# Front of a two-layer kernel: block mask on two engines, token statistics on ScalarE, other warm-up counts

## The chip, the cores and the metric

One Trainium2 chip, 8 cores, one launch. Each core computes 128 of the 1,024 token rows and shares nothing with the others while it runs. The metric is the device time of the slowest core in microseconds (us). Every core runs the same program on other tokens.

## The reference

`x` has 2 streams of 512 tokens by 512 features. Four residual steps follow one another, each `x = x + layernorm(f(layernorm(x)))`, with these four `f`:

```python
w_masked = weight * (mask.reshape(nb, 32, kb, 32).sum((1, 3)) > 0)   # as 32 x 32 blocks
f0 = x @ w_masked.T
f1 = (silu(x @ w_gate.T + b_gate) * (x @ w_up.T + b_up)) @ w_down.T + b_down      # 1376 inner features
f2 = attention over the 512 tokens of the stream (head size 128), then @ Wo + bo
f3 = a gated network as f1 on x / 128, its inner and outer results truncated to int8
```

The change lies in the norm ahead of `f0`, in `f0` ("mix"), and in the norm behind it and the one ahead of `f1` ("in1").

## The kernel before, in words

Each core holds all four tiles of 128 tokens of its stream (tile 0 is its own), since attention needs keys and values of all; layers 0 and 1 are done for four tiles, layer 3 for the own one. The five engines run five instruction lists written out by hand, each in its own order, tied by counting semaphores. Nothing is reordered: an instruction that waits holds all behind it on its engine. float32 matmuls are made of three passes over split operands: a high part (a cast on ACT), and a low part (the value less its high part: a subtraction on DVE or POOL, lines 431, 441, 448, 831, 851, 859, 876).

SP issues the loads in the order: x tiles 0 and 1 (L383), four mask chunks (L388), four chunks of the mix weights (L390), x tiles 2 and 3, and then group after group of the gate and up weights (512 KB each, `load_gu`, L371) and the down weights (256 KB, L376). Mask, mix weights and masked weights lie in the four slots of `raw_gu` that the gate weights use next, so the load of gate group 0 waits until mask chunks 0 and 1 are applied, that of group 1 until chunks 2 and 3 are, and so on.

The front in its order:
- DVE takes the mean of x tiles 0 and 1 (`centre`: bn_stats L761, bn_aggr L764, the negated mean L783), ACT subtracts it (`norm_in`, L585), PE transposes the tile by four matmuls (L1182), ACT copies the transposed tile to its high part (`xT_high`, L529) and DVE makes the low part (L859). The in0 norm is not divided by its deviation; that is put into the epsilon of the norm behind mix (`eps_mix`, L904), which needs the variance of the in0 tile.
- DVE sums each mask chunk in blocks (L865), PE adds them across partitions (`spread_blocks`, L1193), DVE compares with zero (`keep_blocks`, L871), POOL multiplies all four weight chunks by the result (`mask_chunk`, L469), ACT makes the high parts (`mix_high`, L596), DVE the low parts (`mix_low`, L876).
- PE does the mix product of tiles 0 and 1 chunk by chunk (L1210, L1217), transposes tiles 2 and 3 and does their product (`mix_tokens_high` L1227, `mix_tokens_low` L1233). Between, `keep_warm` issues matmuls on zeros (L1188) by the counts of line 29.
- Of the mix result DVE takes bn statistics tile by tile, POOL the root (`root`, L425: variance plus epsilon to the power -0.5), DVE adds the residual (L799) and takes the statistics of in1, POOL their root, DVE makes a shift (L789), ACT applies scale and shift (L585), PE transposes. POOL has the low parts of gate groups 0 and 1 behind the roots in its list.
- Then the first gated network starts: `gate_up` (L1171, L1172, L1175) and `down` (L1163 to L1165). Its first three units work on tiles 0 and 1 alone. Between `gate_up(2)` and `down(1)` PE transposes in1 tiles 2 and 3; until then their mix result must have been normed, added and normed again on DVE, POOL and ACT, between the units' own `silu` (L553), `product` (L914), `g_high` (L563) and `product_low` (L923).

```python
            norm_in("in0", 2, T_IN0)        # ACT, before
            norm_in("in0", 3, T_IN0)
            xT_high(T_IN0, 2, ring[:, 2])
            xT_high(T_IN0, 3, ring[:, 3])
            gu_high(0)
            gu_high(1)
            norm_in("in1", 0, T_IN1)
            d_high(0)
            xT_high(T_IN1, 0, acc[:, 0])
            norm_in("in1", 1, T_IN1)
            d_high(1)
            xT_high(T_IN1, 1, acc[:, 1])
            act.wait_ge(bias_loaded, 32)
            silu(0)
```

## Time and profile before

| | us |
|---|---|
| median of 3 runs | 178.9 (177.89 to 179.86) |
| the profiled execution | 179.4 |
| its span, slowest core (core 7) | 177.2 |
| its span, fastest core (core 4) | 173.9 |
| PE, DVE, ACT, POOL busy in the span of core 7 | 160.5, 127.0, 88.7, 61.5 |

The profile page is of core 7, the slowest. A span runs from a core's first to its last instruction; what the measured time has beyond it (179.4 less 177.2) lies around the program. A row of the timeline gives start, duration (both in us), engine, line, operation, output<-input, shapes and count; several like instructions are merged into one row with a count. In brackets stands how long the engine stood idle before the row and on what. Durations overlap by some 0.1 us where instructions follow one another, as each is counted to its last write.

### The profile page before, as it was taken

To read this page: it belongs to the slowest core of one execution; us is meant where nothing else is said; L and a number is where in the kernel's file an instruction comes from. 1 tells how busy PE (TensorE), PEld (TensorE's weight loads), DVE (VectorE), ACT (ScalarE), POOL (GpSimd) and SP (SyncE) were. 2 spreads that over 40 slices of the span, in tenths; PEclk is the share of its full clock that TensorE was granted. 3 is DMA by queue.
4 is the path that set the end of the run, shared out by engine and by line. 5 is a ranking of instruction groups with operands and counts; after the bars stand their busy time and mean duration, and the time that the engine had idled before them with its cause. 6 is when DMAs were issued, how large, how long until landed. Compare 5 with 4: busy or idle time off the path is not lost.

```text
span 177.2 us, 2894 instructions; the slowest of 8 cores (173.9 to 177.2 us)
## 1 busy us (share of the span) xinstructions
PE 160.5 (91%) x1017; PEld 139.0 (78%) x1017; DVE 127.0 (72%) x256; ACT 88.7 (50%) x157; POOL 61.5 (35%) x66
## 2 busy tenths in 40 slices
PE   7736999999999999999999999999999999999720
PEld 7634776999999888888888999998799878778620
DVE  0845579785977547357977767287898898999783
ACT  3604456546655743365393435223667975642611
POOL 2027039781344649053652445122221711000001
PEclk9996599999999999999999999999999999999985
DMA  5986895354066401999979552400000252000001
GB/s 164 186 179 212 258 293 160 118 173 108 12 227 191 178 0 12 271 273 288 303 277 204 197 171 84 120 4 0 2 0 0 40 203 59 4 0 0 0 0 59
DMA packets 9518, 22.28 MB, mean 126 GB/s; under 512 B 1568, under 2 KB 1952, under 8 KB 9504
## 3 DMA queue, kind: packets, MB, share of 16 engines
q1 hardware_dynamic: 9360, 22.04, 42.3%
q8 instruction: 8, 0.13, 0.3%
q10 hardware_dynamic: 144, 0.07, 0.2%
q14 instruction: 6, 0.05, 0.1%
HBM read 21.84 MB, written 0.26 MB: 125 GB/s over the span
## 4 chain that ended last, share of the span: by engine, by line
PE 67%; issue 16%; DMA 6%; DVE 4%; ACT 2%; SPq 2%; POOL 1%; POOLq 0%; DVEq 0%
PE ring L1175 13%; PE ring L1172 13%; PE ring L1171 12%; DMA raw_gu<-w_mix_dram 6%; PE acc L1163 5%; PE acc L1164 5%; PE acc L1165 5%; PE acc L1210 3%; PE acc L1182 2%; PE acc L1227 2%; PE acc L1217 1%; DVE stats L761 1%; SPq L388 1%; ACT y L585 1%; PE acc L1175 1%
## 5 line engine op out<-in xcount | busy, mean ns | idle before, releaser
L431 POOL TENSOR_TENSOR wgu_lo<-raw_gu,wgu_hi 128x512 fp32r<-128x512 f32 x18 | 29.3, 1631 | 35.9 <-ACT wgu_hi L535 35.9
L1172 PE MATMUL ring<-xT_hi,wgu_lo 128*128 128x256 f32 (+1 forms) x120 | 35.6, 318 | 0.0
L1171 PE MATMUL ring<-xT_hi,wgu_hi 128*128 128x256 f32 (+1 forms) x120 | 35.6, 318 | 0.0
L425 POOL TENSOR_TENSOR rstd<-var_eps,minus_half 128x1 f32<-128x1 f32 x19 | 10.8, 570 | 55.6 <-DVE var_eps L768 55.5
L1171 PEld LDWEIGHTS ring<-xT_hi,wgu_hi 128*128 128x128 f32 x120 | 22.8, 190 | 2.1 <-ACT xT_hi L529 0.2
L1172 PEld LDWEIGHTS ring<-xT_hi,wgu_lo 128*128 128x128 f32 x120 | 22.8, 190 | 1.9
L535 ACT CAST wgu_hi<-raw_gu 128x1024 fp32r<-128x1024 f32 x21 | 21.8, 1046 | 3.6 <-DMA raw_gu<-ffn_gu_dram 3.6
L1175 PE MATMUL ring<-xT_lo,wgu_hi 128*128 128x256 f32 (+1 forms) x120 | 23.5, 318 | 0.0
L831 DVE TENSOR_TENSOR wgu_lo<-raw_gu,wgu_hi 128x512 fp32r<-128x512 f32 x18 | 16.7, 930 | 9.2 <-ACT wgu_hi L535 9.2
L563 ACT CAST g_hi<-prod 128x256 fp32r<-128x256 f32 (+2 forms) x17 | 8.0, 470 | 30.5 <-DVE prod L914 30.5
L851 DVE TENSOR_TENSOR wd_lo<-raw_d,wd_hi 128x512 fp32r<-128x512 f32 x16 | 21.2, 1329 | 0.6 <-ACT wd_hi L540 0.6
L1175 PEld LDWEIGHTS ring<-xT_lo,wgu_hi 128*128 128x128 f32 x120 | 18.5, 191 | 1.6
L1163 PE MATMUL acc<-wd_hi,g_hi 128*128 128x512 f32 x40 | 15.8, 396 | 0.0
L1164 PE MATMUL acc<-wd_lo,g_hi 128*128 128x512 f32 x40 | 15.7, 392 | 0.0
L1165 PE MATMUL acc<-wd_hi,g_lo 128*128 128x512 f32 x40 | 15.6, 389 | 0.0
L914 DVE SCALAR_TENSOR_TENSOR prod<-ring,bu,sil 128x256 f32<-128x256 f32 (+1 forms) x17 | 9.5, 557 | 7.7 <-issue 4.2
L553 ACT ACTIVATE sil<-ring,bg 128x256 f32<-128x256 f32 (+1 forms) x17 | 9.1, 537 | 10.8 <-PE ring L1175 10.8
L923 DVE TENSOR_TENSOR g_lo<-prod,g_hi 128x256 fp32r<-128x256 f32 (+2 forms) x17 | 8.7, 512 | 7.2 <-ACT g_hi L563 7.2
L761 DVE BATCH_NORM_STATS2 stats<-x 128x6 f32<-128x512 f32 x12 | 8.2, 686 | 4.3 <-DMA x<-x_in_dram 4.3
L540 ACT CAST wd_hi<-raw_d 128x512 fp32r<-128x512 f32 x18 | 11.0, 614 | 0.7 <-DMA raw_d<-ffn_d_dram 0.7
L1401 PE MATMUL ring<-wgu_hi,xT_hi 128*128 128x512 f32 (+1 forms) x24 | 9.1, 383 | 0.0
L761 DVE BATCH_NORM_STATS2 stats<-acc 128x6 f32<-128x512 f32 x9 | 6.2, 692 | 3.9 <-PE acc L1217 2.9
(206 smaller groups left out, 341.2 us busy)
## 6 DMA issues: line engine op xcount, KB each, us to landing
raw_gu<-ffn_gu_dram SPq DMA_DIRECT2D x22, 512.0 KB, 5.0
raw_d<-ffn_d_dram SPq DMA_DIRECT2D x22, 256.0 KB, 5.4
x<-x_in_dram SPq DMA_DIRECT2D x4, 256.0 KB, 5.7
raw_gu<-mask_dram SPq DMA_DIRECT2D x4, 256.0 KB, 5.3
raw_gu<-w_mix_dram SPq DMA_DIRECT2D x4, 256.0 KB, 10.2
raw_gu<-w_qkv_dram SPq DMA_DIRECT2D x1, 768.0 KB, 5.1
bo<-b_o_dram SPq DMA_DIRECT2D x1, 256.0 KB, 3.8
raw_gu<-w_o_dram SPq DMA_DIRECT2D x1, 256.0 KB, 5.7
```

Of the source, the lines that this page charges most:

```text
L431: G.tensor_tensor(lo[:, 0].rearrange("p k m -> p (k m)"), raw_gu[:, r, 0:KC * P], f32(hi[:, 0].rearrange("p k m -> p (k m)")), ALU.subtrac ...
L535: S.copy(gu_parts(g)[0].rearrange("p a k m -> p (a k m)"), raw_gu[:, r]).then_inc(gu_hi_ready, 1)
L540: S.copy(down_parts(g)[0], raw_d[:, g % NR]).then_inc(d_hi_ready, 1)
L761: V.bn_stats(stats[:, e], src).then_inc(stats_done, 1)
L831: V.tensor_tensor(lo[:, 1].rearrange("p k m -> p (k m)"), raw_gu[:, r, KC * P:], f32(hi[:, 1].rearrange("p k m -> p (k m)")), ALU.subtract ...
L851: V.tensor_tensor(lo, raw_d[:, g % NR], f32(hi), ALU.subtract).then_inc(d_lo_ready, 1)
L1163: nc.tensor.matmul(dst, w_hi, m_hi, start=first, stop=False)
L1164: nc.tensor.matmul(dst, w_hi, m_lo, start=False, stop=False)
L1165: ins = nc.tensor.matmul(dst, w_lo, m_hi, start=False, stop=last)
L1171: nc.tensor.matmul(dst, w[0], m[0], start=start and q == 0, stop=False)
L1172: nc.tensor.matmul(dst, w[late], m[1 - late], start=False, stop=False)
L1175: ins = nc.tensor.matmul(dst, w[1 - late], m[late], start=False, stop=stop and q == len(terms) - 1)
```

## The change

The text of the change is "Front: two engines mask, ACT takes statistics of tiles 2 and 3, first gate weights' parts between the roots, squares last, second tile's norm on VectorE". What it does:
- Mask chunks 0 and 2 are multiplied on POOL, 1 and 3 on DVE, each with its own semaphore. On DVE the order becomes: low parts of x tiles 0 and 1, block sums of chunks 0 to 2, keep 0, block sum 3, keep 1, and then mix low 0, mask 1, mix low 1, mask 3, mix low 2, mix low 3.
- DVE no longer takes bn statistics of in0 tiles 2 and 3. ACT sums the tile with an accumulating Identity (`sum_x`), scales the sum to minus the mean, and adds it (`centre_x`); later it squares the centred tile with an accumulating Square (`square_x`). DVE makes `eps_mix` of tiles 2 and 3 from that, and waits for it ahead of the statistics of mix tile 2.
- The cast of gate group 0 on ACT (`gu_high(0)`) moves from behind the transposes' copies of tiles 2 and 3 to between `centre_x(2)` and `sum_x(3)`. POOL has its gate low part between the two mix roots, its up part between the two in1 roots, and waits for the in1 tiles 0 and 1 before those of group 1.
- The in1 norm of tile 1 is applied by DVE in one instruction and no longer by a shift on DVE and an activation on ACT. Both squares stand behind `d_high(1)` and ahead of `silu(0)` on ACT.
- The matmuls on zeros: 8, 32, 26 and 20 of them instead of four times 12. The mix product of tiles 0 and 1 goes tile by tile for its end, so that tile 0 ends before tile 1.

```diff
--- before.py
+++ after.py
@@ -26,7 +26,7 @@
...
-WARM_UP, WARM_START, WARM_IN1, WARM_PROB, WARM_NORMS, WARM_FFN1 = 40, 12, 10, 8, 42, 4
+WARM_UP, WARM_T, WARM_SUMS, WARM_KEEP, WARM_MASK, WARM_IN1, WARM_PROB, WARM_NORMS, WARM_FFN1 = 40, 8, 32, 26, 20, 10, 8, 42, 4
@@ -64,13 +64,13 @@
...
-NORMS = ([("in0", t) for t in range(TT)]
+NORMS = ([("in0", t) for t in range(2)]
          + [norm for t0, t1 in HALVES for name in ("mix", "in1") for norm in ((name, t0), (name, t1 - 1))]
...
-SCALED = [*(("in0", t) for t in range(TT)), *(("in1", t) for t in range(TT)), ("in2", 0), ("in2", 1), ("in2", 2)]
+SCALED = [("in0", 0), ("in0", 1), ("in1", 0), ("in1", 2), ("in1", 3), ("in2", 0), ("in2", 1), ("in2", 2)]
@@ -98,7 +98,7 @@
...
-    return e + 1 - TT
+    return e + 1 - 2
@@ -187,6 +187,9 @@
...
         eps_mix = sb("eps_mix", [P, TT])
+        x_sum = sb("x_sum", [P, 2])
+        x_shift = sb("x_shift", [P, 2])
+        x_square = sb("x_square", [P, 2])
         eps_total = sb("eps_total", [P, 1])
@@ -220,11 +223,13 @@
...
             "in_shift_ready neg_mean_ready mean_own_ready att_centred silu1_scale_ready")
-        eps_mix_ready = sem("eps_mix_ready")
+        eps_mix_ready, x_sum_ready, x_shift_ready, x_square_ready = sems(
+            "eps_mix_ready x_sum_ready x_shift_ready x_square_ready")
         y_ready, transposed, xT_hi_ready, xT_lo_ready = sems("y_ready transposed xT_hi_ready xT_lo_ready")
         acc_ready, z_ready, x_updated = sems("acc_ready z_ready x_updated")
-        blk_summed, blk_spread, keep_ready, masked, mix_hi_ready = sems(
-            "blk_summed blk_spread keep_ready masked mix_hi_ready")
+        blk_summed, blk_spread, keep_ready, mix_hi_ready = sems(
+            "blk_summed blk_spread keep_ready mix_hi_ready")
+        masked = [sem(f"masked{k}") for k in range(KC)]
         mix_lo_ready = [sem(f"mix_lo_ready{k}") for k in range(KC)]
@@ -356,7 +361,8 @@
...
                 if g < 2:
-                    sp.wait_ge(masked, 2 * g + 2)
+                    sp.wait_ge(masked[2 * g], 1)
+                    sp.wait_ge(masked[2 * g + 1], 1)
                 elif g < NR:
@@ -468,7 +474,7 @@
...
                                 stage[:, k].rearrange("p (b c) -> p b c", c=BLK),
-                                keep[:, k].unsqueeze(2).broadcast_to([P, D // BLK, BLK]), ALU.mult).then_inc(masked, 1)
+                                keep[:, k].unsqueeze(2).broadcast_to([P, D // BLK, BLK]), ALU.mult).then_inc(masked[k], 1)
@@ -483,14 +489,15 @@
...
                 G.memset(ones_blk[b * BLK:(b + 1) * BLK, b * BLK:(b + 1) * BLK], 1.0).then_inc(ones_set, 1)
-            for k in range(KC):
-                mask_chunk(k)
+            mask_chunk(0)
+            mask_chunk(2)
             root("mix", 0)
+            gate_low(0)
             root("mix", 1)
-            gate_low(0)
             root("in1", 0)
...
             root("in1", 1)
+            pool.wait_ge(y_ready, T_IN1 + 2)
             gate_low(1)
@@ -592,8 +599,28 @@
...
             def mix_high(k):
-                act.wait_ge(masked, k + 1)
+                act.wait_ge(masked[k], 1)
                 S.copy(chunk(wide_hi, k), masked_w[:, k]).then_inc(mix_hi_ready, 1)
+            def sum_x(t):
+                act.wait_ge(x_loaded[t], 16)
+                S.activation(y[:, t], x[:, t], ACT.Identity, accum_out=x_sum[:, t - 2:t - 1]).then_inc(x_sum_ready, 1)
+                act.wait_ge(x_sum_ready, t - 1)
+                S.activation(x_shift[:, t - 2:t - 1], x_sum[:, t - 2:t - 1], ACT.Identity,
+                             scale=-1.0 / D).then_inc(x_shift_ready, 1)
+            def centre_x(t):
+                act.wait_ge(x_shift_ready, t - 1)
+                act.wait_ge(y_ready, T_IN0 + t)
+                S.activation(y[:, t], x[:, t], ACT.Identity, bias=x_shift[:, t - 2:t - 1]).then_inc(y_ready, 1)
+            def square_x(t):
+                act.wait_ge(y_ready, T_IN0 + t + 1)
+                S.activation(sil[:, t - 2], y[:, t], ACT.Square,
+                             accum_out=x_square[:, t - 2:t - 1]).then_inc(x_square_ready, 1)
@@ -601,19 +628,23 @@
...
                 mix_high(k)
-            norm_in("in0", 2, T_IN0)
-            norm_in("in0", 3, T_IN0)
+            sum_x(2)
+            centre_x(2)
+            gu_high(0)
+            sum_x(3)
+            centre_x(3)
             xT_high(T_IN0, 2, ring[:, 2])
             xT_high(T_IN0, 3, ring[:, 3])
-            gu_high(0)
             gu_high(1)
...
             xT_high(T_IN1, 0, acc[:, 0])
-            norm_in("in1", 1, T_IN1)
+            xT_high(T_IN1, 1, acc[:, 1])
             d_high(1)
-            xT_high(T_IN1, 1, acc[:, 1])
+            square_x(2)
+            square_x(3)
             act.wait_ge(bias_loaded, 32)
+            act.wait_ge(x_square_ready, 2)
             silu(0)
@@ -809,7 +840,7 @@
...
                 if name == "mix":
-                    dve.wait_ge(eps_mix_ready, 1)
+                    dve.wait_ge(eps_mix_ready, 1 + t // 2)
                 norm(name, t, acc[:, t], meanwhile, eps_mix[:, t:t + 1] if name == "mix" else EPS)
@@ -865,6 +896,14 @@
...
+            def mask_chunk(k):
+                dve.wait_ge(keep_ready, k // 2 + 1)
+                dve.wait_ge(mix_loaded[k], 16)
+                V.tensor_tensor(masked_w[:, k].rearrange("p (b c) -> p b c", c=BLK),
+                                stage[:, k].rearrange("p (b c) -> p b c", c=BLK),
+                                keep[:, k].unsqueeze(2).broadcast_to([P, D // BLK, BLK]), ALU.mult).then_inc(masked[k], 1)
             def keep_blocks(h):
@@ -886,22 +925,23 @@
...
             centre(1)
-            for h in range(2):
-                for k in range(*HALVES[h]):
-                    sum_blocks(k)
+            xT_low(T_IN0, 0, ring[:, 0])
+            xT_low(T_IN0, 1, ring[:, 1])
+            sum_blocks(0)
+            sum_blocks(1)
+            sum_blocks(2)
             keep_blocks(0)
-            xT_low(T_IN0, 0, ring[:, 0])
+            sum_blocks(3)
+            dve.wait_ge(aggr_done, 2)
+            e = NORM["in0", 0]
+            V.tensor_scalar(eps_mix[:, 0:2], mv[:, e:e + 2, 1], EPS, EPS, ALU.add, ALU.mult).then_inc(eps_mix_ready, 1)
             keep_blocks(1)
-            xT_low(T_IN0, 1, ring[:, 1])
             mix_low(0)
+            mask_chunk(1)
             mix_low(1)
-            centre(2)
+            mask_chunk(3)
             mix_low(2)
-            centre(3)
             mix_low(3)
-            dve.wait_ge(aggr_done, TT)
-            e = NORM["in0", 0]
-            V.tensor_scalar(eps_mix[:], mv[:, e:e + TT, 1], EPS, EPS, ALU.add, ALU.mult).then_inc(eps_mix_ready, 1)
@@ -936,11 +976,13 @@
...
             xT_low(T_IN0, 2, ring[:, 2])
-            in_shift("in1", 1)
+            norm_in("in1", 1, T_IN1)
             xT_low(T_IN0, 3, ring[:, 3])
...
             xT_low(T_IN1, 1, acc[:, 1])
+            dve.wait_ge(x_square_ready, 2)
+            V.tensor_scalar(eps_mix[:, 2:4], x_square[:], EPS / D, EPS * EPS, ALU.mult, ALU.add).then_inc(eps_mix_ready, 1)
             result_norm("mix", A_MIX, 2)
@@ -1201,23 +1243,21 @@
...
-            def mix_chunk_high(k):
+            def mix_chunk_high(k, t):
                 pe.wait_ge(mix_hi_ready, k + 1)
-                for t in range(2):
-                    wait_xT(T_IN0, t + 1)
-                    for x_part in (xT_hi, xT_lo):
-                        nc.tensor.matmul(acc[:, t], x_part[:, k, tok(t)], chunk(wide_hi, k),
-                                         start=k == 0 and x_part is xT_hi, stop=False)
-            def mix_chunk_low(k):
+                wait_xT(T_IN0, t + 1)
+                for x_part in (xT_hi, xT_lo):
+                    nc.tensor.matmul(acc[:, t], x_part[:, k, tok(t)], chunk(wide_hi, k),
+                                     start=k == 0 and x_part is xT_hi, stop=False)
+            def mix_chunk_low(k, t):
                 pe.wait_ge(mix_lo_ready[k], 1)
-                for t in range(2):
-                    ins = nc.tensor.matmul(acc[:, t], xT_hi[:, k, tok(t)], chunk(wide_lo, k), start=False,
-                                           stop=k == KC - 1)
-                    if k == KC - 1:
-                        ins.then_inc(acc_ready, 1)
+                ins = nc.tensor.matmul(acc[:, t], xT_hi[:, k, tok(t)], chunk(wide_lo, k), start=False,
+                                       stop=k == KC - 1)
+                if k == KC - 1:
+                    ins.then_inc(acc_ready, 1)
@@ -1270,22 +1310,28 @@
...
             transpose_tile(T_IN0, 0, ring[:, 0])
-            keep_warm(WARM_START, ring[:, 2])
+            keep_warm(WARM_T, ring[:, 2])
             transpose_tile(T_IN0, 1, ring[:, 1])
-            keep_warm(WARM_START, ring[:, 2])
+            keep_warm(WARM_SUMS, ring[:, 2])
             pe.wait_ge(ones_set, 1 + P // BLK)
             spread_blocks(0)
-            keep_warm(WARM_START, ring[:, 2])
+            keep_warm(WARM_KEEP, ring[:, 2])
             spread_blocks(1)
-            keep_warm(WARM_START, ring[:, 2])
-            mix_chunk_high(0)
-            mix_chunk_high(1)
-            mix_chunk_low(0)
-            mix_chunk_high(2)
-            mix_chunk_low(1)
-            mix_chunk_high(3)
-            mix_chunk_low(2)
-            mix_chunk_low(3)
+            keep_warm(WARM_MASK, ring[:, 2])
+            for t in range(2):
+                mix_chunk_high(0, t)
+            for t in range(2):
+                mix_chunk_low(0, t)
+            for t in range(2):
+                mix_chunk_high(1, t)
+            for t in range(2):
+                mix_chunk_low(1, t)
+            for t in range(2):
+                mix_chunk_high(2, t)
+            for t in range(2):
+                mix_chunk_high(3, t)
+                mix_chunk_low(2, t)
+                mix_chunk_low(3, t)
             transpose_tile(T_IN0, 2, ring[:, 2])
...
```

## Rows read from the trace of the kernel before

**Rows 1.** Spans and granted clock of the cores.

```profile
core 1: 174.5 us, clock 0.988
...
core 4: 173.9 us, clock 0.987
...
core 7: 177.2 us, clock 0.965
```

**Rows 2.** Timeline of PE, core 7; last, a step of its chain (start, us, what).

```profile
23.31 1.03 PE L1182 MATMUL ring<-ident,y 128*128 128x128 f32 x8
24.68 0.47 PE L1227 MATMUL acc<-wide_hi,xT_hi 128*128 128x512 f32 x1 [0.33 <-ACT xT_hi L529]
...
32.55 0.30 PE L1171 MATMUL ring<-xT_hi,wgu_hi 128*128 128x256 f32 x1
...
42.60 1.23 PE L1182 MATMUL acc<-ident,y 128*128 128x128 f32 x8
...
30.26 0.82 ACT y L585
```

**Rows 3.** Windows of cores 7 and 0: five busy times, granted clock, DMA share, GB/s.

```profile
15.00:20.00 5.00, 4.25 (x11) 3.00 (x10) 3.65 (x9) 2.75 (x5) 2.98 (x3) 0.50 0.67 216
...
10.00:15.00 5.00, 3.83 (x30) 3.81 (x31) 4.55 (x9) 0.97 (x2) 2.35 (x3) 0.66 1.02 257
```

**Rows 4.** Timelines of PE, idle before block matmuls: core 7, core 6, core 4.

```profile
12.07 0.41 PE L1193 MATMUL acc<-blk_rows,ones_blk 128*128 128x32 f32 x2 [2.52 <-DVE blk_rows L865]
...
10.64 0.38 PE L1193 MATMUL acc<-blk_rows,ones_blk 128*128 128x32 f32 x2 [2.04 <-DVE blk_rows L865]
...
9.95 0.38 PE L1193 MATMUL acc<-blk_rows,ones_blk 128*128 128x32 f32 x2 [1.11 <-DVE blk_rows L865]
```

**Rows 5.** Timeline of ACT, core 7, from the last mix weight chunk on.

```profile
18.02 0.62 ACT L596 CAST wide_hi<-raw_gu 128x512 fp32r<-128x512 f32 x1 [0.84 <-POOL raw_gu L469]
18.54 0.72 ACT L585 ACTIVATE y<-x,neg_mr 128x512 f32<-128x512 f32 x1
...
24.91 2.02 ACT L535 CAST wgu_hi<-raw_gu 128x1024 fp32r<-128x1024 f32 x2
...
31.82 0.59 ACT L529 CAST xT_hi<-acc 128x512 fp32r<-128x512 f32 x1 [0.24 <-PE acc L1182]
34.27 0.48 ACT L553 ACTIVATE sil<-ring,bg 128x256 f32<-128x256 f32 x1 [1.86 <-PE ring L1175]
```

**Rows 6.** Timeline of ACT, core 7: table load, smallest activation, accumulator read.

```profile
1.17 1.28 ACT L590 ACT_TABLE_LOAD   x1 [1.17 <-PEq L1507]
2.46 0.20 ACT L590 ACTIVATE act_scratch<-minus_half 128x1 f32<-128x1 f32 x1
...
137.69 0.19 ACT L682 ACTIVATION_READ_ACCUMULATOR prob<-acc,neg_max 128x1 f32 x1
```

**Rows 7.** Gate group 0, core 7: its issue, and the time to landing.

```profile
15.55 0.33 SPq L371 DMA_DIRECT2D raw_gu<-ffn_gu_dram  x1
...
DMA to landing us min/median/max: 4.6/4.6/4.6
```

**Rows 8.** Timelines of mask and mix low parts: core 7, then three of core 4.

```profile
14.26 3.72 POOL L469 TENSOR_TENSOR raw_gu<-raw_gu,keep 128x512 f32<-128x512 f32 x3 [1.02 <-DMA raw_gu<-w_mix_dram]
...
12.08 4.97 POOL L469 TENSOR_TENSOR raw_gu<-raw_gu,keep 128x512 f32<-128x512 f32 x4 [10.22 <-DVE keep L871]
...
13.81 2.33 DVE L876 TENSOR_TENSOR wide_lo<-raw_gu,wide_hi 128x512 fp32r<-128x512 f32 x2 [1.24 <-ACT wide_hi L596]
17.07 0.68 DVE L876 TENSOR_TENSOR wide_lo<-raw_gu,wide_hi 128x512 fp32r<-128x512 f32 x1
```

**Rows 9.** Timeline of DVE, core 7: mix tile 2, in1 tile 3, a norm on DVE.

```profile
33.05 0.69 DVE L761 BATCH_NORM_STATS2 stats<-acc 128x6 f32<-128x512 f32 x1
...
42.05 0.21 DVE L789 TENSOR_SCALAR neg_mr<-mv,rstd 128x1 f32<-128x1 f32 x1 [0.66 <-POOL rstd L425]
...
131.37 0.55 DVE L776 TENSOR_SCALAR y<-x,mv,rstd 128x512 f32<-128x512 f32 x1
```

## The prediction, made before the changed kernel was run

> **What bounds the kernel now.** I read the page first: the span is 177.2 us, PE is busy for 160.5 of it, and the chain that ended last gives PE 67%. The change touches only the front, so the next view is the spans by core [rows 1]. The eight cores run one program and differ by 3.3 us, and the slow ones have the lower granted clock. Then the timeline of PE, for where a core stands at fixed points [rows 2]: on core 7 the product of tiles 2 and 3 (L1227) starts at 24.68, the first `gate_up` at 32.55 (I call this point G), and the in1 transposes of tiles 2 and 3 at 42.60. The same transposes start between 39.80 and 42.60 on the cores, and span less this start is 134.6 to 134.8 on those that I compared (core 7: 177.2 - 42.6 = 134.6; core 1: 174.5 - 39.8 = 134.7). So behind this point all cores cost the same, and the measured time is the latest of eight fronts, plus 134.6, plus the 2.2 us that the profiled execution (179.4) has around its span.
>
> Why is core 7 late? The windows view has its clock at 0.50 over 15 to 20 us [rows 3], the lower level of 1.2 GHz, while it does the mix product. Before the fall PE stood idle for 2.52 us for the block sums [rows 4]. The timelines of the cores give a clean split: five cores have such an idle time of 2.04 (core 6) to 2.57 us, and the clock fell on all five; cores 1, 2 and 4 have at most 1.11 there, and it did not fall. One fall is worth 3.4 us at the lower level on core 0 (0.66 over 5 us is 3.4 us at a half) and twice that on cores 3, 6 and 7.
>
> **The change, part by part, on core 7.**
>
> *Zeros.* The new counts put 32 zero matmuls where 12 stood, and DVE's block sums no longer hold up the first spread. 12 take 0.83 us at full clock, so 32 take some 1.8 and end at about 9.6; the spread follows at 10.4, so the idle time falls from 2.5 to under 1.4 us. By the split of [rows 4] the early fall goes. That is the gain. Bounds: nothing if it falls all the same; the full 2.8 us between cores 7 and 1 if all else stayed.
>
> *Masks.* DVE takes chunk 1 when it has landed, at about 14.2 where POOL began [rows 8]. Then follow in a row: mask 1 0.68, high part 0.62, low part 0.68, mask 3 0.60, high part 0.62, and four hand-overs of 0.04. This ends at 17.6, where the last high part ended at 18.64 [rows 5]. A DVE instruction on two SBUF operands is 0.68 alone; on core 4 two of them that met a running POOL one took 2.33, so the second waited some 0.9 [rows 8]. With masks on both engines at once I add 0.4 (0 to 1.0). The Trainium skill (GPSIMD Engine Reference, Key points) has the two engines share their SBUF interfaces, with contention when DVE has two SBUF inputs; the row just read agrees.
>
> *Statistics on ACT.* An activation of 128x512 is 0.72, the read of an accumulator adds 0.1 net of overlap, the tiny activation 0.20 [rows 5, 6], each waiting for the one before it (0.05). So `sum_x` and `centre_x` cost 0.82 + 0.25 + 0.77, 1.84 us a tile, and 3.7 for both, where before ACT had only 1.4 and DVE the rest beside it. Behind it queues everything on ACT. Tile 2 is done at 19.4 (19.8 with the contention).
>
> *The cast of gate group 0.* It stands now between the tiles. Its weights landed at 15.55 + 4.6 = 20.15 [rows 7], behind x tile 3 on the same queues, and an issue half a microsecond earlier moves that little (I take 20.15; 19.4 at best). So ACT waits for a DMA ahead of tile 3, which it did not before. Cast 0.98 (half of the 2.02 for two, less overlap), `sum_x` 0.82, small step 0.25, `centre_x` 0.77: tile 3 is ready at 22.95. The copy of transposed tile 2 follows, 0.55, and with the 0.14 of issue L1227 starts at 23.65. Before it was 24.68 under the low clock; on the undisturbed core 1 it was 21.90, so there this is a loss of 1.7.
>
> *The stretch to G.* It was 32.55 - 24.68 = 7.87. The second in1 tile came late: PE waited for 0.82 of ACT work [rows 2] and 0.44 of DVE's shift. With the norm of tile 1 in one DVE instruction of 0.55 [rows 9], the gate parts on POOL between the roots (1.3 us each, on a path with more than 1 us to spare, since PE now starts later than its mix results) I take off 0.76: 7.1. Bounds 6.9 and 7.9. G comes to 30.75, 1.8 earlier on core 7, and 0.9 later than the 29.8 or so of core 1.
>
> *Squares.* The last copy on ACT (L529) started at G - 0.73 and silu(0) at G + 1.72 after 1.86 idle [rows 5]. Now `d_high(1)` and two squares of 0.82 stand behind that copy: they end at G + 2.0. They fit in ACT's idle time, but DVE waits for them ahead of mix tile 2, whose statistics started at G + 0.5 [rows 9] and now start at G + 2.1. Behind it stand on DVE both mix norms, a residual, product(0), and the chain to in1 tile 3, which ends at 42.05 + 0.21 on DVE and 0.8 later on ACT, at 43.1, just when PE wants it: its eight transposes take 1.23 [rows 2], where the eight at 23.31 took 1.03. There is no slack to hide 1.6 us. Some of it is caught where the chain waited for PE's units and for POOL (0.66 before L789 alone), so I take 1.1 for PE (0.3 to 1.6).
>
> *A new idle time.* PE ends the product of tiles 0 and 1 at about 19.8, transposes tile 2 until 20.2, and then waits for tile 3 until 22.95: 2.7 us, 1.6 to 2.3 on the cores where the parts landed earlier or the masks met. There are no zeros in this place. By the split of [rows 4] the clock falls again, now in the product of tiles 2 and 3, which is bound by PE. One fall of 3.4 us at half rate costs 1.7 us, two in a row 3.4.
>
> *Sum.* 177.2 - 1.8 (G) + 1.1 (squares) + 1.7 (clock) = 178.2, and with 2.2 around it 180.4 us. A core whose group 0 lands as late and whose masks meet is at most 0.5 worse. Against the median of 178.9 this is +0.8%; what can be told from no change here is about 1%.
>
> *Table.* Square is not in the trace. If the table in use has it, a square costs as Identity does. If not, two loads of 1.28 [rows 6] stand ahead of silu(0). The Trainium skill (ScalarE: Activation LUTs, Table sets) names relu, copy, identity and abs as in every set, and Square is not among those it names. By that rule the squares end 1.28 later, the silu 2.56.
>
> **Rivals.**
> 1. *The clock holds in the new idle time* (PE's busy stretches on both sides are longer than before the old fall; against: five of five falls behind 2.04 us and more). 180.4 - 1.7 = 178.7: the early gain is paid out to ACT's lateness and the squares. Chance 0.30.
> 2. *Faster: ACT is not late.* The weights of group 0 land before ACT wants them, as on core 4, where they were issued at 14.2 and landed at 17.4; L1227 then starts near 22.8 on every core, the clock holds, and the squares cost 0.3: 178.7 - 0.85 - 0.8 = 177.0. It decides if PE waits less than 1.5 us for tile 3. Against it: even without a wait for the DMA ACT needs 1.84 + 0.98 + 1.84 behind 17.6. Chance 0.17.
> 3. *Two falls in a row on the latest core*, as on cores 3, 6 and 7: 180.4 + 1.7 = 182.1. Chance 0.13.
> 4. *Square needs its own table.* The chain of tile 3 starts 1.28 later and silu(0) 2.56 later: 181.7 to 182.5. Chance 0.04.
> 5. *The zeros do not hold the clock early*, so the change does not do what it is for: G as late as before or later, 181 to 183. Chance 0.04.
>
> **How the numbers follow.** The forecast has 0.32. The range reaches from 177.4 (rival 2 without its last part) to 182.3 (rival 3 with the bounds of the squares); the forecast's own range is 179.5 to 181.4. Faster by over 1% (below 177.1): half of rival 2 and what I may have missed, 0.17. Slower by over 1% (above 180.7): rivals 3, 4, 5 and some 0.4 of the forecast, 0.36. Within 1%: 0.47.
>
> **What would show it.** Right: no idle time over 1.5 us ahead of L1193 and clock 1.00 until 20 us on nearly all cores; PE idle for 2 to 2.7 us between the transposes of tiles 2 and 3, ended by ACT; the cast of group 0 waiting for its DMA on most cores; a clock of about a half for 3.4 us starting between 22 and 25 on several; DVE idle for 1.3 to 1.6 us ahead of the statistics of mix tile 2. Wrong: tile 3 ready before 21.5, a granted clock of 1.00 all through, fronts under 40.5 on all eight cores, or a square that takes another time than 0.72.

## The result, and the profile after

The changed kernel took 181.3 us (median of 4 executions, 180.09 to 182.91) where the kernel before took 178.6; the ratio is 1.014, 95% interval 1.009 to 1.020. So it is slower, by about 1.4%; the interval reaches from just under 1% to 2%. The forecast was 180.4, with 177.4 to 182.3 as its range. The profiled execution is the longest of the four, 182.91. In a few executions of any kernel the cores of a die run at a lower clock and the time is over 186 us; the figures from spans below leave these out.

First the spans of its cores, against [rows 1].

```profile
core 0: 176.5 us, clock 0.992
...
core 5: 180.8 us, clock 0.971
```

Seven cores lie between 175.6 and 177.1, at a clock of 0.986 to 0.992; one is 3.7 us above the next. There are two results in one number, then: what all cores pay, and what the latest core pays on top. Core 0 stands for the first, core 5 for the second. (G, as in the prediction, is the start of the first `gate_up` matmul, L1213 in the changed kernel.) The timeline of PE, core 0, and as the last row core 5, against [rows 2, 4]:

```profile
11.54 0.38 PE L1235 MATMUL acc<-blk_rows,ones_blk 128*128 128x32 f32 x2 [0.34 <-DVE blk_rows L896]
...
21.00 0.60 PE L1224 MATMUL ring<-ident,y 128*128 128x128 f32 x4
22.92 0.66 PE L1224 MATMUL ring<-ident,y 128*128 128x128 f32 x4 [1.33 <-ACT y L617]
23.48 0.47 PE L1267 MATMUL acc<-wide_hi,xT_hi 128*128 128x512 f32 x1
...
30.51 0.29 PE L1213 MATMUL ring<-xT_hi,wgu_hi 128*128 128x256 f32 x1
...
36.88 0.50 PE L1205 MATMUL acc<-wd_hi,g_hi 128*128 128x512 f32 x1 [0.44 <-DVE g_lo L963]
...
41.23 0.60 PE L1224 MATMUL acc<-ident,y 128*128 128x128 f32 x4
42.54 0.66 PE L1224 MATMUL acc<-ident,y 128*128 128x128 f32 x4 [0.71 <-ACT y L592]
...
24.41 1.11 PE L1224 MATMUL ring<-ident,y 128*128 128x128 f32 x4 [3.73 <-ACT y L617]
```

The idle time before the block sums has gone from 2.51 to 0.34 us on core 0 (0.34 to 1.69 on the eight). PE now stands before tile 3 instead: 1.33 us on core 0, 3.73 on core 5. And what was one row of eight transposes at 42.60 is now two of four, 1.31 us apart, because ACT's norm of tile 3 comes late.

ACT, core 0 (first rows: last mix chunk to the cast of group 0; then the squares), and core 5 (last two rows), against [rows 5]:

```profile
18.08 0.62 ACT L603 CAST wide_hi<-raw_gu 128x512 fp32r<-128x512 f32 x1 [0.84 <-DVE raw_gu L903]
18.61 0.63 ACT L608 ACTIVATE y<-x 128x512 f32<-128x512 f32 x1
19.14 0.19 ACT L608 ACTIVATION_READ_ACCUMULATOR y<-x 128x1 f32 x1
19.36 0.20 ACT L610 ACTIVATE x_shift<-x_sum 128x1 f32<-128x1 f32 x1
19.59 0.72 ACT L617 ACTIVATE y<-x,x_shift 128x512 f32<-128x512 f32 x1
20.23 1.03 ACT L542 CAST wgu_hi<-raw_gu 128x1024 fp32r<-128x1024 f32 x1
...
30.77 0.63 ACT L622 ACTIVATE sil<-y 128x512 f32<-128x512 f32 x1
31.30 0.19 ACT L622 ACTIVATION_READ_ACCUMULATOR sil<-y 128x1 f32 x1
31.40 0.62 ACT L622 ACTIVATE sil<-y 128x512 f32<-128x512 f32 x1
31.92 0.19 ACT L622 ACTIVATION_READ_ACCUMULATOR sil<-y 128x1 f32 x1
32.23 0.47 ACT L560 ACTIVATE sil<-ring,bg 128x256 f32<-128x256 f32 x1
...
21.70 1.04 ACT L542 CAST wgu_hi<-raw_gu 128x1024 fp32r<-128x1024 f32 x1 [2.29 <-DMA raw_gu<-ffn_gu_dram]
...
23.64 0.72 ACT L617 ACTIVATE y<-x,x_shift 128x512 f32<-128x512 f32 x1
```

On core 5 the cast of group 0 waited 2.29 us for its DMA, with tile 3's sum, shift and centring queued behind it; on core 0 it waited for nothing, on the six others 0.2 us at most. The transfer was not issued late on core 5 (15.26, between 15.09 and 16.43 on the eight cores). It took longer: 6.4 us from issue to landing there, 3.2 to 4.3 on the seven others. What held it up is not shown. Core 5, then core 0:

```profile
DMA to landing us min/median/max: 6.4/6.4/6.4
...
DMA to landing us min/median/max: 3.2/3.2/3.2
```

What the wait did to core 5 is in its windows, against [rows 3]: the clock is at the lower level, 1.2 GHz, all through 25 to 30 us, while PE is busy without a pause.

```profile
20.00:25.00 5.00, 1.26 (x9) 0.94 (x7) 3.52 (x11) 3.07 (x6) 2.73 (x4) 0.86 0.96 272
25.00:30.00 5.00, 5.00 (x14) 3.96 (x13) 3.19 (x8) 2.75 (x4) 3.38 (x5) 0.50 0.82 304
```

DVE, core 0: low parts and masks in a row, and its wait for the squares, against [rows 8, 9].

```profile
12.65 0.88 DVE L937 TENSOR_SCALAR eps_mix<-mv 128x2 f32<-128x2 f32 x1
...
14.20 1.27 DVE L915 TENSOR_TENSOR wide_lo<-raw_gu,wide_hi 128x512 fp32r<-128x512 f32 x1 [0.40 <-ACT wide_hi L603]
15.39 0.68 DVE L903 TENSOR_TENSOR raw_gu<-raw_gu,keep 128x512 f32<-128x512 f32 x1
16.75 0.69 DVE L915 TENSOR_TENSOR wide_lo<-raw_gu,wide_hi 128x512 fp32r<-128x512 f32 x1 [0.68 <-ACT wide_hi L603]
17.36 0.68 DVE L903 TENSOR_TENSOR raw_gu<-raw_gu,keep 128x512 f32<-128x512 f32 x1
...
32.14 0.17 DVE L985 TENSOR_SCALAR eps_mix<-x_square 128x2 f32<-128x2 f32 x1 [1.06 <-ACT sil L622]
32.41 0.70 DVE L792 BATCH_NORM_STATS2 stats<-acc 128x6 f32<-128x512 f32 x1
```

Mask 3 (the second L903) stands in DVE's order behind low part 1, which waits 0.68 for ACT, which waited for mask 1. Mask 1 in turn stood behind low part 0, which waited for ACT's copy of POOL's mask 0 and then took 1.27 us.

### The profile page after: what moved, and what is told of

Read it like the earlier page. It is cut to its first block, busy times and chain, and to the rows that moved or that the text cites. A ratio compares the mean times of both kernels' runs of the same rounds, so it can differ in the third digit from the quotient of the medians.

```text
span 180.8 us, 2977 instructions; the slowest of 8 cores (175.6 to 180.8 us)
## 1 busy us (share of the span) xinstructions
PE 163.1 (90%) x1055; PEld 142.1 (79%) x1055; DVE 127.9 (71%) x253; ACT 91.0 (50%) x166; POOL 58.4 (32%) x64
## 4 chain that ended last, share of the span: by engine, by line
PE 57%; issue 16%; DVE 9%; DMA 8%; ACT 4%; POOL 2%; SPq 1%; POOLq 0%; DVEq 0%
PE ring L1217 11%; PE ring L1214 11%; PE ring L1213 11%; PE acc L1205 5%; PE acc L1206 5%; PE acc L1207 5%; DMA raw_gu<-w_mix_dram 5%; DMA raw_gu<-ffn_gu_dram 4%; PE acc L1267 3%; DVE stats L792 3%; PE acc L1224 2%; POOL rstd L431 1%; SPq L394 1%; ACT y L592 1%; PE acc L1217 1%
## 5 line engine op out<-in xcount | busy, mean ns | idle before, releaser
L1213 PE MATMUL ring<-xT_hi,wgu_hi 128*128 128x256 f32 (+1 forms) x120 | 35.6, 318 | 0.0
L1213 PEld LDWEIGHTS ring<-xT_hi,wgu_hi 128*128 128x128 f32 x120 | 22.8, 190 | 2.1 <-ACT xT_hi L536 0.2
L862 DVE TENSOR_TENSOR wgu_lo<-raw_gu,wgu_hi 128x512 fp32r<-128x512 f32 x18 | 17.8, 991 | 8.6 <-ACT wgu_hi L542 8.6
L882 DVE TENSOR_TENSOR wd_lo<-raw_d,wd_hi 128x512 fp32r<-128x512 f32 x16 | 20.7, 1301 | 0.0
L1205 PE MATMUL acc<-wd_hi,g_hi 128*128 128x512 f32 x40 | 15.9, 399 | 0.5 <-DVE g_lo L963 0.5
L1230 PE MATMUL ring<-idle 128*128 128x128 bf16 x150 | 9.7, 219 | 0.0
L792 DVE BATCH_NORM_STATS2 stats<-x 128x6 f32<-128x512 f32 x10 | 6.9, 688 | 3.9 <-DMA x<-x_in_dram 3.9
L1230 PEld LDWEIGHTS ring<-idle 128*128 128x128 bf16 x150 | 8.9, 99 | 0.6 <-issue 0.5
```

The lines of the kernel that those rows point to most:

```text
L862: V.tensor_tensor(lo[:, 1].rearrange("p k m -> p (k m)"), raw_gu[:, r, KC * P:], f32(hi[:, 1].rearrange("p k m -> p (k m)")), ALU.subtract ...
L882: V.tensor_tensor(lo, raw_d[:, g % NR], f32(hi), ALU.subtract).then_inc(d_lo_ready, 1)
L1205: nc.tensor.matmul(dst, w_hi, m_hi, start=first, stop=False)
L1213: nc.tensor.matmul(dst, w[0], m[0], start=start and q == 0, stop=False)
L1230: nc.tensor.matmul(dst[:, 0:P], idle[:], idle[:], start=True, stop=True)
```

## The experiments

Every kernel from e1 to e12 was timed beside the kernel before. To part the two results named above, I worked out figures from the spans of every execution: "typical" is the median of the eight spans, "latest" is the longest less that median, and "outside" is the measured time less the longest span. Each is a mean over n executions. The kernel before lies at 174.6 to 174.8, 1.4 to 1.9 and 2.2 in the four sessions. The standard error of a typical figure is about 0.1 us (0.2 for the changed kernel), that of a latest one 0.1 to 0.4 (0.7 for the changed kernel, which has only four).

```
kernel                                  median us    ratio (95%)             typical  latest  outside  n
before                                  178.3-178.7                          174.7    +1.6    2.2      103
changed kernel                          181.30       1.0143 (1.0088-1.0197)  176.25   +3.0    2.2      4
e1  changed, cast behind tile 3         180.44       1.0089 (1.0052-1.0126)  176.19   +1.2    2.5      6
e2  changed, squares early              179.19       1.0027 (0.9994-1.0060)  175.16   +1.6    2.5      12
e3  changed, zeros between tiles 2, 3   179.56       1.0074 (1.0045-1.0104)  176.42   +0.9    2.2      12
e5  e2 and e3                           178.71       1.0009 (0.9979-1.0039)  175.24   +1.1    2.2      12
e6  changed, statistics on DVE          179.25       1.0034 (1.0007-1.0060)  175.92   +1.3    2.2      12
e9  changed, masks on POOL              179.19       1.0039 (1.0010-1.0068)  176.00   +1.1    2.2      11
e10 e9, e2 and e3                       177.39       0.9940 (0.9913-0.9968)  174.81   +0.9    1.9      12
e12 changed, old counts of zeros        180.05       1.0102 (1.0058-1.0147)  176.25   +1.9    2.2      6
e4  before, new counts of zeros         178.04       0.9988 (0.9952-1.0025)  174.32   +1.3    2.6      12
e7  e4 and DVE norm of in1 tile 1       176.85       0.9915 (0.9878-0.9951)  173.84   +1.1    2.2      11
e8  e4 and masks on two engines         179.47       1.0058 (1.0027-1.0089)  176.21   +1.4    2.1      12
e11 before, DVE norm of in1 tile 1      177.64       0.9959 (0.9930-0.9988)  174.39   +1.5    1.8      12
```

(The median of e1 is that of all eight executions; of the six used for the spans it is 179.88.)

Two things must be read from this table before the experiments. The first is that "latest" of the changed kernel is poorly known. Its four values are 1.2, 2.2, 4.2 and 4.4. e2, which leaves everything up to the product of tiles 2 and 3 as it is, has 1.6 over twelve; the sixteen together have 1.9, with five at 2.8 or more. The kernel before has 1.7 over 103, with six at 2.8 or more. So what is shown of the loss is the typical core's 1.55 us. The other 1.4 us, of the latest core, shrink to 0.3 over the sixteen, which is within their error. Where it is said below that the latest core gains, it is against this 3.0.

The second is that "outside" is not the same for all kernels: 1.8 (e11) to 2.6 (e4), where the kernel before has 2.2 in every session. It lies around the program, has no cause in any trace kept here, and is as large as some of the effects looked for.

**e1, the cast of group 0 moved back.**

```diff
             centre_x(2)
-            gu_high(0)
             sum_x(3)
...
             xT_high(T_IN0, 3, ring[:, 3])
+            gu_high(0)
...
             root("mix", 0)
-            gate_low(0)
             root("mix", 1)
+            gate_low(0)
```

> The changed kernel with the cast of gate group 0 on ACT back behind the copies of tiles 2 and 3, and its low part on POOL back behind both mix roots. Theory A (the loss is ACT waiting for the load of group 0 and casting it ahead of tile 3, with the clock falling behind the idle time that this opens on PE, plus the squares): PE's idle time ahead of the transpose of tile 3 falls from 1.3 to 1.6 us (3.7 us on core 5) to 0.3 to 0.6 us, no core's clock falls in the front, L1267 starts 1 us earlier on ordinary cores; the slowest span is 175.0 to 176.3 us and the time 177.5 to 178.7 us, about that of the kernel before. Theory B (the loss lies in the two mask engines meeting and in the statistics on ACT as such): spans fall by less than 0.3 us, time 180.5 to 181.5 us.

The front half of A came: tile 3's product starts at 22.21 on core 0 instead of 23.48, PE waits 0.36 before tile 3, and the figure of the latest core falls by 1.8 us. But the typical core gains nothing, and the size of A was missed: 180.44, or 179.88, lies above its range, between the two. Nor did the clock hold on all cores: core 4, whose masks came late, fell for 3.4 us in the first product, behind an idle time of 1.48 us, and is the latest at 178.0. Timelines of DVE and POOL, core 0:

```profile
25.80 0.21 DVE L820 TENSOR_SCALAR neg_mr<-mv,rstd 128x1 f32<-128x1 f32 x1 [1.14 <-POOL rstd L431]
...
23.95 1.31 POOL L437 TENSOR_TENSOR wgu_lo<-raw_gu,wgu_hi 128x512 fp32r<-128x512 f32 x1 [1.11 <-ACT wgu_hi L542]
25.20 0.56 POOL L431 TENSOR_TENSOR rstd<-var_eps,minus_half 128x1 f32<-128x1 f32 x1
```

The later cast makes POOL's gate part late (1.11), it stands ahead of the root of in1 tile 0, and DVE waits 1.14 for that root (0.72 to 1.26 on the eight cores). The wait only changed its place.

**e2, the squares ahead of the in1 copies on ACT.**

```diff
+            square_x(2)
+            square_x(3)
             xT_high(T_IN1, 0, acc[:, 0])
             xT_high(T_IN1, 1, acc[:, 1])
             d_high(1)
-            square_x(2)
-            square_x(3)
```

> The changed kernel with both squares moved ahead of the two in1 copies on ACT, into idle time of 1.25 us there. Theory A: DVE's idle time of 1.06 us ahead of the epsilon of tiles 2 and 3 goes, and with it PE's 0.45 us ahead of the first down product and 0.7 us ahead of the transpose of in1 tile 3; every core is 1.0 to 1.2 us shorter, and the time is about 180.2 us, as falls of the clock stay. Theory B (squares are hidden): no core changes by more than 0.2 us, time 181.3 us.

The typical core gains 1.1 us. Core 0's timeline of PE shows the two places where it came from: the wait before L1205 is gone (no such row is left), and that before tile 3 is 0.27 instead of 0.71.

```profile
40.56 0.60 PE L1224 MATMUL acc<-ident,y 128*128 128x128 f32 x4
41.44 0.66 PE L1224 MATMUL acc<-ident,y 128*128 128x128 f32 x4 [0.27 <-ACT y L592]
```

**e3, zeros between the transposes of tiles 2 and 3.**

```diff
             transpose_tile(T_IN0, 2, ring[:, 2])
+            keep_warm(24, ring[:, 0])
             transpose_tile(T_IN0, 3, ring[:, 3])
```

> The changed kernel with 24 matmuls on zeros between the transposes of in0 tiles 2 and 3 on PE, and nothing else. They take 1.3 us and hide in idle time of 1.3 to 3.7 us. Theory A: the clock stays at 1.00 in the front of all eight cores, ordinary cores keep 175.5 to 177 us, the slowest loses its 3 us of low clock but not its late load: 177 to 178 us, and the time is 179.2 to 180 us. Theory C (the low clock has nothing to do with this idle time): a core still falls in about every execution, time 181.3 us.

The granted clock stayed at 1.00 in the front of all eight cores. The typical core gains nothing (it had no fall), the latest 2.1 us against the four executions. The safer comparison is over all kernels that share this front: without these zeros (changed kernel and e2) 1.9 us over 16 executions, five of them at 2.8 or more; with them (e3 and e5) 1.0 over 24, none above 2.3. So the zeros remove the late core that comes up in some executions, and are worth about 0.9 us in the mean. Core 1 of e3 is still at 177.3: there tile 3 came 1.4 us later than on core 0, but the clock held, so lateness was paid once and not with a fall on top.

**e4, the new counts of zeros alone, in the kernel before.**

```diff
             transpose_tile(T_IN0, 0, ring[:, 0])
-            keep_warm(WARM_START, ring[:, 2])
+            keep_warm(8, ring[:, 2])
             transpose_tile(T_IN0, 1, ring[:, 1])
-            keep_warm(WARM_START, ring[:, 2])
+            keep_warm(32, ring[:, 2])
...
-            keep_warm(WARM_START, ring[:, 2])
+            keep_warm(26, ring[:, 2])
...
-            keep_warm(WARM_START, ring[:, 2])
+            keep_warm(20, ring[:, 2])
```

> The kernel before with nothing of the change but the counts of the zero matmuls (8, 32, 26, 20 for 12, 12, 12, 12). In this kernel the idle time ahead of the second block product stays on cores whose last mask chunk lands late, but on the others the zeros cover it. Theory A (early falls of the clock are what spreads the spans before): most cores keep clock 1.00, spans 173.9 to 175.5 us, time 176.5 to 177.7 us, ratio 0.985 to 0.995. Rival: the zeros do nothing or delay the mix product, time 178.6 us or more.

In the profiled execution one core fell instead of five, but the median moved by 0.4 us and the interval includes no change; the expected 176.5 to 177.7 was missed. The spans did shorten: against the kernel before in the same session typical is 0.2 less and latest 0.5 less. Of these 0.7 us the time outside the spans, 2.6 instead of 2.2, took back 0.45.

**e5, e2 and e3 together.**

> The changed kernel with two edits at once: the squares of tiles 2 and 3 ahead of the in1 copies on ACT, and 24 zero matmuls between the transposes of in0 tiles 2 and 3. Theory A: the two losses are separate ones, the squares on every core (about 1.2 us of front) and the fall of the clock on the core whose gate weights land last. With both gone all eight spans are 174.8 to 176.0, the granted clock is 1.00 up to 30 us on all cores, and the time is 177.5 to 178.4. Theory B: both edits act on the same wait, so together they bring no more than the better one: 178.8 to 179.8.

Neither: 178.71 lies between the two ranges. Typical is that of e2 and latest near that of e3, so the two losses are separate ones, as A has it, but the sum is smaller than I had put it.

**e6, statistics of tiles 2 and 3 back on DVE,** the cast of group 0 and the roots as in e1, all four epsilons of the mix norms in one.

```diff
-            sum_x(2)
-            centre_x(2)
-            gu_high(0)
-            sum_x(3)
-            centre_x(3)
+            norm_in("in0", 2, T_IN0)
+            norm_in("in0", 3, T_IN0)
...
             mask_chunk(3)
+            centre(2)
             mix_low(2)
+            centre(3)
             mix_low(3)
```

> The changed kernel with the statistics of tiles 2 and 3 back on DVE (bn_stats and bn_aggr between the masks and the low parts, no sums, no squares on ACT, all four mix epsilons in one), and the cast of gate group 0 and the order of the roots as in the kernel before. Zeros, two-engine masks, order of the mix chunks and the second in1 tile on DVE stay as changed. Theory A: the statistics on ACT are what costs, 1 us before L1267 and 1 us at the wait for the squares. Then the product of tiles 2 and 3 starts near 22.0, the spans are 174.0 to 175.5 and the time is 176.8 to 178.0. Theory B: DVE, which now has two masks, four low parts and two statistics of 0.55 to 0.8 in a row, becomes late by as much: tile 3 is ready no earlier than 22.5 and the time is 178.6 to 180.0.

B: tile 3's product starts at 23.20 on core 3, where it started at 23.28 in the changed kernel (22.02 to 23.90 on the eight cores, where it was 22.49 to 25.18). Beside the masks on DVE, DVE's statistics are as late as ACT's. Against e1, which has the same order otherwise, the typical core gains 0.3 us.

**e7, e4 with the second in1 tile normed on DVE.**

```diff
             xT_low(T_IN0, 2, ring[:, 2])
-            in_shift("in1", 1)
+            norm_in("in1", 1, T_IN1)
...
             xT_high(T_IN1, 0, acc[:, 0])
-            norm_in("in1", 1, T_IN1)
-            d_high(1)
             xT_high(T_IN1, 1, acc[:, 1])
+            d_high(1)
```

> The kernel before with the new counts of zeros (8, 32, 26, 20) and the second in1 tile normed by one DVE instruction, nothing else of the change. Theory A: the DVE norm takes 0.4 to 0.8 us out of the wait of PE between the two in1 transposes, and that time reaches the end, so the time is 177.2 to 177.7, 0.4 to 0.8 under the 178.0 of the zeros alone. Theory B: the time goes into the next wait (the transposes of tile 3 at 42 us wait for ACT and DVE anyway): 177.9 to 178.4.

176.85: the best kernel of the study, faster than before by 0.85% (0.5 to 1.2), and under the range of A. Timeline of PE, core 3, of e4:

```profile
26.11 0.66 PE L1182 MATMUL acc<-ident,y 128*128 128x128 f32 x4
...
28.15 0.66 PE L1182 MATMUL acc<-ident,y 128*128 128x128 f32 x4
...
39.60 1.24 PE L1182 MATMUL acc<-ident,y 128*128 128x128 f32 x8
```

and of e7:

```profile
26.08 0.66 PE L1182 MATMUL acc<-ident,y 128*128 128x128 f32 x4
...
27.87 0.60 PE L1182 MATMUL acc<-ident,y 128*128 128x128 f32 x4
...
39.25 1.26 PE L1182 MATMUL acc<-ident,y 128*128 128x128 f32 x8
```

The second in1 tile comes 1.79 us after the first instead of 2.04, and the gain has grown to 0.35 where the front ends. The typical core shows 0.5. The mean time fell by 1.1 us: 0.5 of it is the typical core, 0.2 the latest, and 0.4 lies outside the spans (2.2 instead of 2.6). So the time fell under A's range by something that the edit's rows do not hold.

**e8, e4 with masks 1 and 3 on DVE.**

```diff
-            for k in range(KC):
-                mask_chunk(k)
+            mask_chunk(0)
+            mask_chunk(2)
...
             mix_low(0)
+            mask_chunk(1)
             mix_low(1)
+            mask_chunk(3)
             centre(2)
```

> The kernel before with the new counts of zeros and the masks of chunks 1 and 3 on DVE, nothing else of the change. Theory A: four masks on two engines end about 1.0 us earlier than on POOL alone, and the time falls by part of it, to 177.2 to 177.8. Theory B: the two engines meet (a DVE instruction beside a POOL one took 1.2 instead of 0.68), and on DVE the masks push the statistics of tiles 2 and 3 back by 1.2 us; tile 3 is the later and the time is 178.2 to 179.2.

B, and more of it: the typical core loses 1.9 us. Core 3 of e4, ACT:

```profile
17.43 0.63 ACT L596 CAST wide_hi<-raw_gu 128x512 fp32r<-128x512 f32 x1 [0.83 <-POOL raw_gu L469]
...
19.14 0.72 ACT L585 ACTIVATE y<-x,neg_mr 128x512 f32<-128x512 f32 x1 [0.46 <-DVE neg_mr L783]
```

and of e8:

```profile
18.11 0.62 ACT L598 CAST wide_hi<-raw_gu 128x512 fp32r<-128x512 f32 x1 [0.84 <-DVE raw_gu L874]
...
20.73 0.72 ACT L587 ACTIVATE y<-x,neg_mr 128x512 f32<-128x512 f32 x1 [0.88 <-DVE neg_mr L785]
```

On this core two engines finish the masks 0.7 us later than one (over the eight cores the last high part ends at 18.2 instead of 18.05 in the median), and the norm of tile 3 starts 1.6 later, as DVE's statistics of tiles 2 and 3 now stand behind two masks as well.

**e9, the changed kernel with all masks on POOL** (the edit of e8 undone).

> The changed kernel with all four masks back on POOL, nothing else undone. Theory A: two engines mask no faster than one here, since DVE's masks stand in a row with its low parts, which wait for ACT, and DVE beside a busy POOL takes 1.2 to 1.5 us for an instruction of 0.68. With POOL alone the last high part ends at about 18.0 instead of 18.7, sum_x of tile 2 starts 0.6 earlier, the product of tiles 2 and 3 (L1267 of the changed kernel) too, and the time is 180.2 to 180.9. Theory B: ACT waits for the DMA of gate group 0 between the two tiles anyway, which takes up what the masks give; the product starts where it did (23.4) and the time is 181.0 to 181.8.

179.19, faster than even A. The typical core gains only 0.25, which is within its error, so B is right about that one. The figure of the latest core falls by 2, but against the sixteen executions of the changed kernel and e2 it is 0.9, and PE's idle time before tile 3 is still 1.40 to 1.58. An earlier load of gate group 0 is a possible cause. Core 5, its issue first in the changed kernel and then in e9:

```profile
15.26 0.33 SPq L377 DMA_DIRECT2D raw_gu<-ffn_gu_dram  x1
...
14.65 0.33 SPq L377 DMA_DIRECT2D raw_gu<-ffn_gu_dram  x1
```

The issue waits for masks 0 and 1, since the weights go where these chunks were. It went from 15.09 to 16.43 on the eight cores to 13.80 to 16.22. But in the changed kernel core 5 was late by its transfer of 6.4 us and not by its issue, and no core of the profiled execution of e9 has such a transfer. So that the earlier issue is what the latest core gained is not shown.

**e10, e9 with e2 and e3.**

> The changed kernel with three edits: masks on POOL, squares ahead of the in1 copies, 24 zeros between the transposes of tiles 2 and 3. It is the best version found that keeps the statistics of tiles 2 and 3 on ACT. Theory A: the masks' cost adds to the other two: 177.9 to 178.4, still over the 176.9 of the kernel before with new zeros and the DVE norm of the second in1 tile, because 1.84 us a tile in a row on ACT keeps the product of tiles 2 and 3 at 22.8 or later where it was at 21.4 to 22.5 there. Theory B: the statistics on ACT cost nothing once the rest is mended: 176.6 to 177.4.

Between the two ranges: 177.39, 0.6% faster than the kernel before. The spans hold 0.8 us of that, all of it on the latest core; 0.3 lies outside. The typical core is no better than that of the kernel before, and 1.0 us later than in e7. That 1.0 is the price of what is left of the change: the statistics in a row on ACT, the cast of group 0 between them, and the other orders on DVE, POOL and PE. The experiments do not part these; A had put it to the statistics, and the product of tiles 2 and 3 does start at 22.37 to 23.37 as A said, where e7 has 21.41 to 22.52.

**e11, the DVE norm alone in the kernel before** (the edit of e7 with the old counts).

> The kernel before with the second in1 tile normed by one DVE instruction, and the old counts of zeros (12 in each place). Theory A: what this edit gives (about 0.7% beside the new zeros) is a shorter wait of PE between the in1 transposes on every core, whatever the clock did before, so it adds alone as well: a ratio of 0.990 to 0.995 to the kernel before, 176.9 to 177.9, with falls of the clock before 20 us on several cores. Theory B: the edit pays only where the clock has not fallen: 0.997 to 1.002.

A by its time, with a ratio, 0.996, a little short of A's, and by its mechanism: seven of eight cores fell before 20 us, and the typical core still gains 0.4. The other half of the 0.7 us lies outside the spans (1.8 instead of 2.2).

**e12, the changed kernel with the old counts.**

> The changed kernel with 12 zeros in each of the four places, as in the kernel before. Theory A: the new counts are what removed the early falls of the clock; without them several cores fall before 20 us as in the kernel before, their fronts are 1 to 2.8 us longer and the time is 182.0 to 183.5. Theory B: the zeros matter little here, since DVE's block sums now stand behind the low parts of x and the first spread comes when it did: 180.8 to 181.9, with the clock at 1.00 until 20 us on at least six cores.

Both missed. The falls came back, on six of eight cores, as A had it, and the time did not rise: 180.05, with a typical core of 176.25, the same as with the new counts (six executions). Core 3 shows why, a window (clock 0.72) and then PE:

```profile
15.00:20.00 5.00, 5.00 (x18) 3.92 (x17) 3.67 (x6) 2.98 (x7) 0.00 (x0) 0.72 0.52 142
```

```profile
21.56 0.60 PE L1224 MATMUL ring<-ident,y 128*128 128x128 f32 x4
22.95 0.66 PE L1224 MATMUL ring<-ident,y 128*128 128x128 f32 x4 [0.79 <-ACT y L617]
```

The fall delays the end of the first product by 0.8 us (21.56 against 20.78 on core 3 of the changed kernel), and the wait for tile 3 shrinks from 1.34 to 0.79. L1267 starts 0.2 later (23.51 against 23.28), as the last mix copy of ACT does (18.09 against 17.88). On this core ACT sets that start, and the low clock before it does not reach the end.

## Why the prediction came out as it did

The direction and the rough size were right, and so were the two places where the typical core loses: PE waits for ACT ahead of tile 3, and DVE waits for the squares. Four steps were not. Two of them cancel on an ordinary core, and the fall that makes up 1.7 us of the forecast came on one core of eight, so part of the agreement of 180.4 with 181.3 is luck.

*Right.* The idle time before the block sums is 0.34 to 1.69 us (forecast: under 1.4; two cores are above) and the clock is 1.00 to 20 us on all cores, so rival 5 falls. The stretch from L1267 to G is 7.03 (7.1), and the statistics of mix tile 2 start at G + 1.9 (G + 2.1). An ordinary core was forecast at 178.2 less the 1.7 of the fall, 176.5, and core 0 has 176.5. Square needs no load: the silu at 32.23 follows the second accumulator read at 31.92 with no table load between, which settles rival 4. The Trainium skill (ScalarE: Activation LUTs, Table sets) has relu, copy, identity and abs in every set; the reading that Square must then load its own is refuted by these rows. A square took 0.63 and not 0.72, which the forecast had named as a sign of being wrong: an activation without a bias operand took 0.63 here, one with it 0.72.

*Term too small: the squares.* Predicted 1.1 us (0.3 to 1.6). On core 0, 41.23 - 30.51 is 10.72 to the first transpose, where [rows 2] had 10.05, and then 0.71 of idle: 1.4. e2 gets 1.1 of it back.

*Step that failed: the masks.* The chain was started at 14.2, when the weights land. On DVE mask 1 stands behind low part 0, which waits for ACT's copy of POOL's mask 0 and often meets POOL's mask 2; it took 0.69 to 1.53. So mask 1 started at 15.39 on core 0, and at 14.31 to 15.66 on the eight cores. From there the chain ran as forecast: 3.31 us to the end of the last high part, at 18.70, where 3.36 had been put. The Trainium skill (GPSIMD Engine Reference, Key points) has the two engines share their SBUF interfaces, with contention for DVE instructions in a 2-port perf mode or with two SBUF inputs. The rows agree for the low parts, which have two inputs. The small L937, which has one, took 0.88 instead of 0.16 and ended with POOL's instruction; whether it ran in such a mode no row shows. In the median of the eight cores the last high part ends at 18.35, and at 18.2 with all masks on POOL (e9). So the forecast gain was not there. The price on the typical core is 0.25 in the changed kernel (e9), within the error, but 1.9 us in the kernel before (e8), where the statistics of tiles 2 and 3 stand behind the masks on DVE.

*Step that failed: the wait of the cast.* Group 0 was to land at 20.15 and to hold ACT on most cores. It held it on one. On the seven others it landed 3.2 to 4.3 us after its issue and ACT waited 0.2 us at most. Tile 3 was still ready at 22.86 on core 0 (forecast 22.95) and L1267 started at 23.48 (23.65), as the masks ended 0.7 later than the forecast's 18.0, while the 0.35 of wait was not there and the two rows of statistics took 1.7 us each and not 1.84. That agreement is luck. It also means that the conditions of rival 2 held on most cores: the weights landed first, and PE waited less than 1.5 us for tile 3 on six of them. What was wrong there was its price: with the masks' late end and the cast between the two rows of statistics, ACT was as late as in the forecast even so, and the squares cost 1.4.

*Step that failed: the new idle time and its fall.* I had 2.7 us of idle and a fall on several cores. Seven cores had 1.31 to 1.56, since the first product ended later than I put it (21.00 instead of 19.8 on core 0) and the transposes of tile 2 took 0.60 and not 0.4. None of them fell. Core 5, with 3.73 because its group 0 landed at 21.66, fell for 6.8 us. So rival 1 holds on seven cores, rival 3 on the one that sets the time in the profiled execution. The four executions show both kinds: 180.09 and 180.27 with latest spans of 177.9 and 178.1, and 182.33 and 182.91 with 180.2 and 180.8. Only the last of them has a trace, so the fall in the other is not shown.

*Step that failed: what the early gain is due to.* "The early fall goes. That is the gain", 1.8 us at G. G came where I put it (30.51 on core 0 for 30.75), but not by the zeros: e12 has the falls back and the same typical core, and e4, with one fall in place of five, gains 0.2 us on the typical core and 0.5 on the latest. In the changed kernel the start of L1267 is ACT's. The forecast also took core 7's fall as what it had to remove, while cores 1, 2 and 4 had none; and the in1 transposes, put at 39.80 at the earliest, start at 39.24 on core 4.

*The sum on the typical core*: 174.7, less 0.4 (zeros, e4), less 0.5 (DVE norm, e7), plus 1.0 (what is left of the change, e10 against e7), plus 0.25 (masks, e9), plus 1.1 (squares, e2) is 176.15; measured 176.25. The steps over e4, e7 and e10 would add up whatever their causes. What the sum tests is that masks and squares, each undone alone, add up to what undoing both gives; it does, within the errors.

## What to carry to other kernels

Work that is split over two engines need not be shorter if each half stands in an in-order queue behind work that waits for the result of the other: write the queue down with its waits before dividing. A cast or copy that waits for a DMA must not stand ahead of work that is already fed; where it must, price a late landing too. And when the time is that of the latest of eight cores, look at the typical core, the latest one and the time outside the spans apart, over many executions. A cure for one often leaves the others as they were (e2 and e3), and four executions are too few to price the latest core.

## What was not expected of the hardware

The length of the idle time alone does not tell whether the clock falls. [Rows 4] gave a clean split at 2.04 us. But in e12 seven cores have the same 2.01 us before the block sums, and five of them fell while two (cores 0 and 6) did not. In e11 core 5 fell behind 1.60 us; in e9 core 7 held behind 3.06. The rows and a window of e9, core 7, then of e11, core 5:

```profile
12.49 0.38 PE L1233 MATMUL acc<-blk_rows,ones_blk 128*128 128x32 f32 x2 [3.06 <-DVE blk_rows L896]
10.00:15.00 5.00, 2.51 (x42) 2.54 (x43) 2.30 (x6) 0.00 (x0) 0.93 (x1) 1.00 0.87 286
...
9.93 0.38 PE L1193 MATMUL acc<-blk_rows,ones_blk 128*128 128x32 f32 x2 [1.60 <-DVE blk_rows L865]
10.00:15.00 5.00, 3.42 (x31) 2.79 (x32) 3.44 (x8) 1.24 (x2) 2.85 (x3) 0.68 0.77 277
```

An ACT activation without a bias operand took 0.63 us where one with it took 0.72. A DVE instruction of 0.17 took 0.44 beside a POOL one in e1 (L985), and one of 0.16 took 0.88 in the changed kernel (L937); both ended with the POOL instruction.
